# The place in SBUF of one moving operand, 64 bytes off a multiple of 512

## The chip, the cores and the metric

The kernel runs on one core of a Trainium2 chip. The metric is the device time of one execution in microseconds; the median of three runs of the kernel before is 1870.97 us (1868.31 to 1871.37).

## The reference

Cross-attention over 32 independent batches, with C = 256 channels and N = 1024 positions. In every batch

```
x_q = w_qk y (transposed),  x_k = w_qk x,  x_v = w_v x + b_v
energy    = x_q x_k                      1024 x 1024
attention = softmax(energy) over a row,
            then divided by 1e-7 + its sum over a column
x_r       = x_v attention
out       = x + relu(w_t (x - x_r) + b_t)
```

All of it is fp32.

## The kernel before, in words

The weights are folded once, in the setup: g = w_qk' w_qk, and hnT = -(w_t w_v)' as a 256 x 256 matrix. So a batch needs gx = g x, energy = y' gx, the softmax, z = x' hnT (1024 positions by 256 channels), the product of z and the attention, and w_t x added to it. To keep fp32 accuracy on fp32r products, each operand is split into a high and a low part (x_hi, x_lo, and so on), and each product is three: hi hi, hi lo, lo hi. In PSUM they add up.

TensorE's instruction stream is written out by hand: `first_pair` (line 711), three times `next_pair` (line 724), `g_block` (line 648) for gx of the next batch, the last passes of `pv_pass` (line 682), then two `z_half` (line 656) for z of the next batch. Every matmul carries its own weight load of 128 columns (LDWEIGHTS, PEld in the profile) that runs beside the matmul ahead of it. The moving operand is what streams past the loaded weights. In `matmul(dst, a, b)` the second argument is the weights, the third the moving operand.

In `z_half` the weights are 128 positions of x_hi or x_lo, which is 512 bytes in each partition, at `x_hi + 4096 kt + 512 tile`. The moving operand is `hnT_hi[:, kt, :]` or `hnT_lo[:, kt, :]`, 256 columns, 1024 bytes. Eight position tiles, two halves of the channels (kt) and three parts make 48 instructions in each batch. In the other products the moving operand has 512 columns: gx in `product` (line 599), p in `pv_pass`, x in `g_block` and `w_block` (line 666).

hnT is written twice in the whole program, at lines 576 and 577, by VectorE in the setup. ScalarE rounds z to z_hi as each half of `z_half` ends (line 282), VectorE subtracts for z_lo (line 412), and TensorE's first product of the next batch (`p1`, line 605) waits for z_lo of the first half, because it writes the bank that z was read from. The first batch has its own order (`very_first_pair`, line 698), with the two `z_half` apart.

SBUF tiles are given their places in the order of the `sb(...)` lines. All tiles from g_hi to res have rows of a multiple of 2048 bytes in a partition, so all of them begin at multiples of 2048 from each other. Behind res come small ones: biases, zeros, sums.

Of the kernel before, what the change touches and what calls it, by code (L numbers as in the profile page):

```python
# [6 lines left out]
FP32R = mybir.dt.float32r  # L7
# [3 lines left out]
P = 128  # L11
# [24 lines left out]
def xattn_kernel(nc: bass.Bass, x: bass.AP, y: bass.AP, w_qk: bass.AP, w_v: bass.AP, b_v: bass.AP,  # L36
                 w_t_T: bass.AP, b_t: bass.AP, out: bass.AP):
    B, C, N = x.shape
    KT = C // P
# [12 lines left out]
    with ctx:  # L52
        def sb(name, shape, dt=FP32):
            return ctx.enter_context(nc.sbuf_tensor(name, shape, dt))
# [2 lines left out]
            return ctx.enter_context(nc.semaphore(name))  # L57

        g_hi, g_lo = sb("g_hi", [P, KT, C], FP32R), sb("g_lo", [P, KT, C], FP32R)
        hnT_hi, hnT_lo = sb("hnT_hi", [P, KT, C], FP32R), sb("hnT_lo", [P, KT, C], FP32R)  # L60
        wtT_hi, wtT_lo = sb("wtT_hi", [P, KT, C], FP32R), sb("wtT_lo", [P, KT, C], FP32R)

        x_sb = [sb(f"x_sb{i}", [P, KT, N]) for i in range(2)]
# [16 lines left out]
        turn_buf = sb("turn_buf", [P, N])  # L80
        res = sb("res", [P, KT, N])

        bv_sb, bt_sb = sb("bv_sb", [P, KT]), sb("bt_sb", [P, KT])
        eps_wb, bias, neg_bias = sb("eps_wb", [P, KT]), sb("bias", [P, KT]), sb("neg_bias", [P, KT])
        zeros = sb("zeros", [P, C])
# [742 lines left out]
```

## Time and profile before

| | us |
|---|---|
| median of three runs | 1870.97 |
| profiled execution | 1869.64 |
| its span, first to last instruction | 1867.7 |
| TensorE (PE) busy | 1859.1 (100%) |
| weight loads (PEld) busy | 1562.4 (84%) |
| VectorE (DVE) busy | 1506.9 (81%) |
| ScalarE (ACT) busy | 1300.3 (70%) |
| GpSimd (POOL) busy | 780.5 (42%) |
| mean busy share of the DMA engines over the span, queue 1 | 15.7% |

Matmuls are pipelined, so the time from one's start to the next is shorter than what the profile gives as its duration. A step here means that time from start to start.

### The profile page before, as it was taken

The page shows a single profiled execution, that of the slowest core. Times are in us where ns is not written, and L with a number is a line of the kernel's source. Part 1 is how long each engine was busy: PE and PEld are TensorE (multiplying, and loading weights), DVE is VectorE, ACT ScalarE, POOL GpSimd, SP SyncE. Part 2 cuts the span into 40 slices and gives each one's busy share as a digit, 9 for nine tenths or more (in the row PEclk, how much of TensorE's full clock was granted, in tenths as well). Part 3 has the DMA queues.
Part 4 walks back from the last instruction along what each step waited for, and adds up shares of the span by engine and source line. Part 5 has one row for each costly group of instructions (what it writes and reads, how often), then busy time and mean ns, then how long its engine had stood idle before and what let it go on. Part 6 is the DMA issues. An engine that isn't in the chain of part 4 may idle for free.

```text
span 1867.7 us, 26374 instructions
## 1 busy us (share of the span) xinstructions
PE 1859.1 (100%) x8884; PEld 1562.4 (84%) x8884; DVE 1506.9 (81%) x2036; ACT 1300.3 (70%) x1793; POOL 780.5 (42%) x415
## 2 busy tenths in 40 slices
PE   9999999999999999999999999999999999999999
PEld 7888888888888888888888888888888888888887
DVE  6888787887877878878778788787787877877878
ACT  6677766677666776667766677766677666776664
POOL 4542444533444334444244452444533444424430
PEclk9999999999999999999999999999999999999999
DMA  3111111011120111111111111111011111111100
GB/s 107 46 46 46 68 67 64 26 45 68 67 68 25 61 49 67 68 45 45 45 67 68 53 37 45 67 68 67 23 54 59 68 67 35 55 45 68 68 12 34
DMA packets 33947, 101.92 MB, mean 55 GB/s; under 512 B 4209, under 2 KB 4977, under 8 KB 33905
## 3 DMA queue, kind: packets, MB, share of 16 engines
q1 hardware_dynamic: 33360, 101.46, 15.7%
q8 instruction: 13, 0.21, 0.0%
q14 instruction: 30, 0.24, 0.0%
q10 hardware_dynamic: 544, 0.00, 0.0%
HBM read 67.90 MB, written 33.55 MB: 54 GB/s over the span
## 4 chain that ended last, share of the span: by engine, by line
PE 96%; DVE 2%; ACT 1%; issue 0%; DMA 0%; SPq 0%; DVEq 0%
PE pv L693 36%; PE row_b L601 19%; PE row_a L601 14%; PE pv L669 9%; PE row_a L661 5%; PE row_b L661 5%; PE row_a L652 4%; PE row_b L652 4%; DVE colsum L445 0%; DMA x_sb<-x 0%; DVE p_sb L427 0%; DVE p_lo L452 0%; PE pv L661 0%; DVE gx_lo L387 0%; DVE s_part L464 0%
## 5 line engine op out<-in xcount | busy, mean ns | idle before, releaser
L201 POOL TENSOR_TENSOR y_lo<-y_raw,y_hi 128x896 fp32r<-128x896 f32 x128 | 279.1, 2202 | 567.5 <-ACT y_hi L258 378.4
L452 DVE SCALAR_TENSOR_TENSOR p_lo<-p_sb,row_inv,p_hi 128x1024 fp32r<-128x1024 f32 x256 | 329.4, 1288 | 96.7 <-ACT p_hi L304 96.7
L287 ACT ACTIVATE ev<-row_b 128x512 f32<-128x512 f32 x384 | 228.5, 595 | 195.1 <-PE row_b L601 195.1
L186 POOL TENSOR_TENSOR x_lo<-x_sb,x_hi 128x1024 fp32r<-128x1024 f32 x63 | 152.5, 2422 | 447.1 <-ACT x_hi L246 447.1
L296 ACT ACTIVATE p_sb<-p_sb,neg_max 128x1024 f32<-128x1024 f32 x256 | 295.1, 1154 | 46.8 <-DVE neg_max L427 42.7
L304 ACT ACTIVATE p_hi<-p_sb,row_inv 128x1024 fp32r<-128x1024 f32 x256 | 292.4, 1142 | 32.8 <-PE pv L693 30.7
L445 DVE SCALAR_TENSOR_TENSOR colsum<-p_sb,row_inv,colsum 128x1024 f32<-128x1024 f32 x224 | 289.6, 1293 | 8.5 <-DVE row_inv L435 0.6
L693 PE MATMUL pv<-p_lo,z_hi 128*128 128x512 f32 x1024 | 273.9, 389 | 0.5 <-DVE p_lo L452 0.5
L693 PE MATMUL pv<-p_hi,z_hi 128*128 128x512 f32 x1024 | 273.9, 389 | 0.0
L693 PE MATMUL pv<-p_hi,z_lo 128*128 128x512 f32 x1024 | 273.7, 389 | 0.0
L693 PEld LDWEIGHTS pv<-p_lo,z_hi 128*128 128x128 f32 x1024 | 192.0, 188 | 41.1 <-DVE p_lo L452 1.3
L693 PEld LDWEIGHTS pv<-p_hi,z_hi 128*128 128x128 f32 x1024 | 192.2, 188 | 40.2
L693 PEld LDWEIGHTS pv<-p_hi,z_lo 128*128 128x128 f32 x1024 | 192.2, 188 | 39.9
L427 DVE CUSTOM_DVE_ANT_0 p_sb<-row_a,ev 128x1024 f32<-128x1024 f32 x128 | 156.5, 1223 | 70.0 <-PE row_a L601 65.0
L601 PE MATMUL row_b<-gx_hi,y_hi 128*128 128x512 f32 x512 | 203.2, 397 | 3.6 <-ACT ev L287 1.8
L601 PE MATMUL row_b<-gx_lo,y_hi 128*128 128x512 f32 x512 | 199.8, 390 | 0.0
L601 PE MATMUL row_b<-gx_hi,y_lo 128*128 128x512 f32 x512 | 199.6, 390 | 0.0
L427 DVE CUSTOM_DVE_ANT_0 p_sb<-row_b,ev 128x1024 f32<-128x1024 f32 x128 | 156.5, 1223 | 10.9 <-PE row_b L601 10.8
L211 POOL TENSOR_TENSOR gx_lo<-ev,gx_hi 128x1024 fp32r<-128x1024 f32 x63 | 150.4, 2409 | 1.3 <-ACT gx_hi L276 1.3
L601 PE MATMUL row_a<-gx_hi,y_hi 128*128 128x512 f32 x384 | 150.1, 391 | 0.0
L601 PE MATMUL row_a<-gx_lo,y_hi 128*128 128x512 f32 x384 | 149.9, 390 | 0.0
L601 PE MATMUL row_a<-gx_hi,y_lo 128*128 128x512 f32 x384 | 149.8, 390 | 0.0
(128 smaller groups left out, 3592.5 us busy)
## 6 DMA issues: line engine op xcount, KB each, us to landing
x_sb<-x SPq DMA_DIRECT2D x64, 512.0 KB, 4.1
out<-res SPq DMA_DIRECT2D x62, 512.0 KB, 2.9
y_raw<-y SPq DMA_DIRECT2D x64, 256.0 KB, 3.6
y_raw<-y SPq DMA_DIRECT2D x32, 512.0 KB, 3.7
out<-res SPq DMA_DIRECT2D x4, 256.0 KB, 2.0
res<-w_qk SPq DMA_DIRECT2D x1, 256.0 KB, 3.6
res<-w_t_T SPq DMA_DIRECT2D x1, 256.0 KB, 7.3
res<-w_v SPq DMA_DIRECT2D x1, 256.0 KB, 7.4
```

The costliest lines, as they stand in the source:

```text
L186: nc.gpsimd.tensor_tensor(x_lo[par][:, kt, :], x_sb[par][:, kt, :], x_hi[par][:, kt, :].bitcast(FP32), ALU.subtract).then_inc(x_lo_done, 1)
L201: nc.gpsimd.tensor_tensor(y_lo[:, :, cols], y_raw[:, 1:8, cols], y_hi[:, :, cols].bitcast(FP32), ALU.subtract).then_inc(y_lo_done, 1)
L287: nc.scalar.activation(ev[:, to, :], bank_b, ACT.Copy, scale=scale).then_inc(b_copied, 1)
L296: nc.scalar.activation(p_sb[r][:, :], p_sb[r][:, :], ACT.Exp, scale=-1.0, bias=neg_max[:, j:j + 1], accum_out=row_sum[:, j:j + 1]).then_in ...
L304: nc.scalar.activation(p_hi[r][:, :], p_sb[r][:, :], ACT.Copy, scale=row_inv[:, j:j + 1]).then_inc(p_hi_done, 1)
L427: nc.vector.tensor_tensor_reduce(out=p_sb[r][:, :], in0=(row_a, row_b)[r][:, :], in1=ev[:, 2 * r:2 * r + 2, :].rearrange("p k n -> p (k n) ...
L445: nc.vector.scalar_tensor_tensor(out=colsum[:, :], in0=p_sb[r][:, :], scalar=inv, in1=colsum[:, :], op0=ALU.mult, op1=ALU.add).then_inc(ac ...
L452: nc.vector.scalar_tensor_tensor(out=p_lo[r][:, :], in0=p_sb[r][:, :], scalar=row_inv[:, j:j + 1], in1=p_hi[r][:, :].bitcast(FP32), op0=AL ...
L601: last = nc.tensor.matmul(dst, a[:, ya, rows_of(t)], g[:, gb, :], start=start and n == 0, stop=n == 2, skip_group_check=not start)
L661: last = nc.tensor.matmul(dst[:, i * C:(i + 1) * C], v[par][:, kt, rows_of(h * NP + i)], w[:, kt, :], start=(kt == 0 and n == 0), stop=(kt ...
L669: last = nc.tensor.matmul(pv[:, mt, cols_of(h)], w[:, kt, rows_of(mt)], v[par][:, kt, cols_of(h)], start=False, stop=(kt == KT - 1 and n = ...
L693: last = nc.tensor.matmul(pv[:, mt, cols_of(h)], z[:, j, rows_of(mt)], p[r][:, cols_of(h)], start=(t + r + n == 0), stop=(t == NP - 1 and ...
```

## The change

The two declarations of hnT move from the third line of tiles to behind res, with a tile of 112 fp32 (448 bytes in a partition) ahead of them that nothing reads or writes:

```
         g_hi, g_lo = sb("g_hi", [P, KT, C], FP32R), sb("g_lo", [P, KT, C], FP32R)
-        hnT_hi, hnT_lo = sb("hnT_hi", [P, KT, C], FP32R), sb("hnT_lo", [P, KT, C], FP32R)
         wtT_hi, wtT_lo = sb("wtT_hi", [P, KT, C], FP32R), sb("wtT_lo", [P, KT, C], FP32R)
...
         turn_buf = sb("turn_buf", [P, N])
         res = sb("res", [P, KT, N])
 
+
+        sb("gap_hnT", [P, 112])
+        hnT_hi, hnT_lo = sb("hnT_hi", [P, KT, C], FP32R), sb("hnT_lo", [P, KT, C], FP32R)
         bv_sb, bt_sb = sb("bv_sb", [P, KT]), sb("bt_sb", [P, KT])
```

448 is 512 less 64: both parts now begin 64 bytes below a multiple of 512 from the start of any block of x_hi and x_lo. The tiles between, wtT to res, move down by 4096 bytes, the small tiles behind up by 448. No instruction and no semaphore changes.

## Rows read from the trace of the kernel before

**Rows 1.** The list of cores; part 1 and part 4 of the page.
```profile
core 0: 1867.7 us, clock 0.999
PE 1859.1 (100%) x8884; PEld 1562.4 (84%) x8884; DVE 1506.9 (81%) x2036; ACT 1300.3 (70%) x1793; POOL 780.5 (42%) x415
PE 96%; DVE 2%; ACT 1%; issue 0%; DMA 0%; SPq 0%; DVEq 0%
```

**Rows 2.** The waits of PE: waited for, us in total, times, longest.
```profile
PE row_b L601 <- ACT ev L287: 1.8, 2, 1.2
```

**Rows 3.** Chain in order of time, 813 to 830 us: start, length, matmuls.
```profile
813.32 2.72 PE row_b L652 x12
...
818.76 5.44 PE pv L693 x24
824.20 2.87 PE row_b L661 x24
```

**Rows 4.** Timeline of PE, 823 to 831 us: start, duration, matmul.
```profile
824.04 0.28 PE L661 MATMUL row_b<-hnT_hi,x_hi 128*128 128x256 f32 x1
824.15 0.28 PE L661 MATMUL row_b<-hnT_lo,x_hi 128*128 128x256 f32 x1
...
829.79 0.40 PE L601 MATMUL row_b<-gx_hi,y_hi 128*128 128x512 f32 x1
830.02 0.40 PE L601 MATMUL row_b<-gx_lo,y_hi 128*128 128x512 f32 x1
830.26 0.39 PE L601 MATMUL row_b<-gx_hi,y_lo 128*128 128x512 f32 x1
830.49 0.40 PE L669 MATMUL pv<-x_hi,wtT_hi 128*128 128x512 f32 x1
830.72 0.39 PE L669 MATMUL pv<-x_hi,wtT_lo 128*128 128x512 f32 x1
830.95 0.39 PE L669 MATMUL pv<-x_lo,wtT_hi 128*128 128x512 f32 x1
```

**Rows 5.** An early stretch: its busy times, granted clock (PEclk) and PE's timeline.
```profile
18.20:20.80 2.60, 2.57 (x6) 2.11 (x7) 2.56 (x3) 1.68 (x3) 1.30 (x2) 0.52 0.00 0
19.16 0.63 PE L601 MATMUL row_b<-gx_hi,y_lo 128*128 128x512 f32 x1
19.59 0.63 PE L601 MATMUL row_a<-gx_hi,y_hi 128*128 128x512 f32 x1
```

**Rows 6.** Setup products: PE's timeline, then durations by line (min/median/max ns).
```profile
14.09 1.89 PE L792 MATMUL pv<-res 128*128 128x256 f32 x8
15.81 0.95 PE L796 MATMUL pv<-bv_sb,res 128*128 128x1 f32 x8
L792 PE MATMUL pv<-res x8: 377/379/379, 14.1 to 15.6; 128*128 128x256 f32 x8
L796 PE MATMUL pv<-bv_sb,res x8: 167/250/250, 15.8 to 16.5; 128*128 128x1 f32 x8
```

**Rows 7.** Line 661: durations of its instructions (min/median/max ns), with their counts.
```profile
L661 PE MATMUL row_b<-hnT_hi,x_hi x248: 277/283/385, 74.4 to 1805.6; 128*128 128x256 f32 x124
...
L661 PE MATMUL pv<-hnT_hi,x_hi x16: 277/283/283, 22.6 to 30.1; 128*128 128x256 f32 x16
```

**Rows 8.** Timeline of PE, 323 to 325 us, behind a late product.
```profile
323.90 0.40 PE L601 MATMUL row_b<-gx_lo,y_hi 128*128 128x512 f32 x1
324.14 0.40 PE L601 MATMUL row_b<-gx_hi,y_lo 128*128 128x512 f32 x1
```

**Rows 9.** The two halves of a block: busy PE, PEld, DVE, ACT, POOL; PEclk, DMA, GB/s.
```profile
824.04:826.91 2.87, 2.87 (x26) 2.87 (x24) 2.80 (x4) 0.72 (x1) 2.87 (x2) 1.00 0.97 336
826.91:829.79 2.88, 2.88 (x27) 2.88 (x25) 2.23 (x2) 1.02 (x1) 2.88 (x3) 1.00 0.01 2
```

**Rows 10.** Timeline of PEld, from the start of the block at 824.04 us.
```profile
824.04 0.19 PEld L661 LDWEIGHTS row_b<-hnT_lo,x_hi 128*128 128x128 f32 x1
```

**Rows 11.** Timeline of DVE around the same block, with idle time and its releaser.
```profile
828.17 1.22 DVE L412 TENSOR_TENSOR z_lo<-row_b,z_hi 128x1024 fp32r<-128x1024 f32 x1 [0.25 <-ACT z_hi L282]
```

More of the change, by code:

```diff
@@ L59, in xattn_kernel @@
         g_hi, g_lo = sb("g_hi", [P, KT, C], FP32R), sb("g_lo", [P, KT, C], FP32R)
-        hnT_hi, hnT_lo = sb("hnT_hi", [P, KT, C], FP32R), sb("hnT_lo", [P, KT, C], FP32R)
         wtT_hi, wtT_lo = sb("wtT_hi", [P, KT, C], FP32R), sb("wtT_lo", [P, KT, C], FP32R)
@@ L81, in xattn_kernel @@
         res = sb("res", [P, KT, N])
+        sb("gap_hnT", [P, 112])
+        hnT_hi, hnT_lo = sb("hnT_hi", [P, KT, C], FP32R), sb("hnT_lo", [P, KT, C], FP32R)
         bv_sb, bt_sb = sb("bv_sb", [P, KT]), sb("bt_sb", [P, KT])
```

## The prediction

> **What bounds the kernel now.** I read the list of cores first: one core, span 1867.7 us at clock 0.999. The profiled execution took 1869.64 us, so 1.9 us lie around the span, and the three timed runs have their median at 1870.97, 1.33 above it; sums below are made against 1869.64. Part 1 of the page has TensorE busy for 100% of the span, and the chain of waits runs through it for 96% [rows 1]. Its table of waits is nearly empty: the longest entry is 1.8 us in two waits [rows 2]. So TensorE is fed all the time, and only the pace of its own instructions can move the end. The view for a pace is the chain in order of time, where a piece divided by its count is the step from one start to the next [rows 3]: products of 512 columns go 12 in 2.72 and 24 in 5.44 us, 226.7 ns each; the 256-column products of line 661 go 24 in 2.87 us, 119.6 ns, and behind the first of a block they settle at (829.79 - 824.15) / 47 = 120.0 ns [rows 4].
>
> What would the columns alone need? In an early stretch the granted clock is 0.52, so nearly all of it at the lower level, 1.2 GHz, and 512-column products start 0.43 us apart, which is 512 / 1.2 = 426.7 ns with nothing on top [rows 5]. One column a cycle at 2.4 GHz is then 213.3 ns for 512 and 106.7 ns for 256. Both shapes therefore show the same excess at full clock, 226.7 - 213.3 = 13.3 and 120.0 - 106.7 = 13.3 ns: it belongs to the instruction, not to its columns. Each instruction has one weight load of 128 columns beside it, and at half pace the excess is gone; it is gone again for the fp32 products of line 792, 256 columns in (1.89 - 0.379) / 7 = 216 ns, about two cycles a column [rows 6]. I read it as the two reads of SBUF, the moving operand's and the next weights', getting in each other's way when the moving read runs at full pace.
>
> **The change part by part.** Every tile from wtT on goes down by 4096 bytes (hnT's two parts of 2048), a multiple of 512, and the small tiles behind the result go up by 448. Distances between all large tiles other than hnT change by multiples of 4096 or not at all. The rows show that such distances don't matter: pairs as different as g with x (line 652) and z with p (line 693) have the same 226.7 ns [rows 3]. These edits I cost at nothing: no instruction, wait or DMA is added, and hnT is written once, in two setup instructions. The small tiles are one-column scalars and sums of VectorE and ScalarE, which TensorE's empty table of waits keeps off the path [rows 2], and zeros, which meets only itself in the products at start and end. I have no row that prices their place and give them 0.
>
> What is left is one distance. In line 661 hnT is the moving operand and the 128 columns of x_hi or x_lo, 512 bytes in a partition, are the weights. All start at multiples of 512 from each other today; afterwards hnT starts 64 bytes, 16 columns, lower. The products concerned are 6 x 248 + 3 x 16 = 1536 [rows 7], where row_b's and the first batch's forms stand, the three on row_a having the same count, 48 in each of 32 batches. One block takes 829.79 - 824.04 = 5.75 us [rows 4], 32 of them 184 us, 9.8% of the span. One ns a step is 1.5 us, 0.08%.
>
> That the place can matter is in the same rows. The steps are not a constant of the shape. The first product of a block starts 0.11 us before the second, all others 0.12 [rows 4], and the shortest of the first form took 277 ns where the median is 283 [rows 7]. Behind the block the 512-column steps are 0.23, 0.24, 0.23, 0.23, 0.23 before they settle [rows 4]. After a late product in another place a step of 0.24 follows [rows 8]. So the excess runs from 6 or 7 ns to some 27 ns (240 - 213.3), by how the load and the stream stand to each other when they meet, and settles at 13.3 where all start on multiples of 512. It is no neighbour's doing: the first half of the block ran with DMA at 0.97 and VectorE busy 2.80 us, the second with 0.01 and 2.23, and they took 2.87 and 2.88 us [rows 9].
>
> Bounds of the new step. Below: the stream alone, 106.7 ns; weight loads alone, in line 796 where a product has one column, go (0.95 - 0.25) / 7 = 0.10 us apart [rows 6], so they allow as much. That is -13.3 ns. Above: the excess doubled as in the 0.24 step, +13.3 ns; the far end is the stream held to the load's pace through the whole load, 128 columns at 1.2 instead of 2.4 GHz, 53 ns of excess, +40 ns. Which value: the nearest row is the first product of the same block, same operands and shape, 6 ns shorter. The reason for the sign: the load of the next weights starts with the product or just behind it (824.04 both) [rows 10], so the stream is ahead of it and, at twice its pace, comes round on it near the end of the load, if places repeat after 512 bytes. Beginning 64 bytes lower puts that meeting 32 cycles later, and less of it is left. I take 6 ns off 32 x 47 = 1504 steps (the first of each block has it already): 9.0 us.
>
> What is late next? The first product behind the block needs z_lo of the first half. VectorE ends it at 828.17 + 1.22 = 829.39, and the product starts at 829.79: 0.40 us of cover [rows 11]. With 24 x 6 = 0.14 us off either half, z_lo comes 0.14 earlier (VectorE idles 0.25 ahead of it) and the product 0.28: 0.26 stays. At -13.3 ns it would be 0.32 and 0.64, z_lo could come only 0.25 earlier, and the cover is used up to 0.01; I'd expect no more than 0.1 us a batch, 3 us, from that. At the forecast it costs nothing. The unsettled steps behind a block are 27 ns above 5 x 226.7 in sum, 0.8 us over 31 batches, and I leave them.
>
> Sum: 1869.6 - 9.0 = 1860.6 for the profiled execution, 1862 for the median.
>
> **The rivals.** *No change* (the excess is not a matter of place). What would be seen: 0.12 everywhere in the block again, 1871 us. For it: the excess is the same 13.3 ns in every pairing of tiles [rows 3, 4], as a fixed cost of a load beside a full-speed stream would be, and places might repeat after 64 bytes, so that the shift is none. Against: steps that differ at one shape and one distance [rows 4, 7, 8]. The same time comes out if the allocator does not put hnT where the diff says. By the Trainium skill, "TensorE: Matmul & The Clock Gate", section "Step-by-step: what each phase is for", loading the next weights takes no read bandwidth from the running product, as there are two independent read ports; by that rule the shift can do nothing and the time is 1871. The trace does not quite agree: the excess vanishes when the stream runs at half pace [rows 5, 6]. I give it 0.22.
>
> *Slower: the stream starts behind the load.* Place: the same 1504 steps. If the load's reads begin within 16 columns of the stream's start, hnT's 64 bytes put the stream behind the load, it meets it in the first columns and is held there instead of at the end. It decides at a lead of 64 bytes. Price: +13.3 ns a step (the 0.24 of [rows 8]) is 20 us, 1891 us; held through the whole load it is +40 ns, 60 us, 1931. For it: the start of the stream and that of the load are nearly one in the records, so the lead is not known from them. Against: the order above, and that the 13.3 ns is far from the 53 that a stream held from the start would show. 0.22: 0.15 for the first price, 0.07 for the second.
>
> *More than half goes.* The meeting is avoided and the step falls to 107 to 111 ns: 9 to 13.3 ns by 1504, 13.5 to 20 us, less up to 3 for z_lo: 1854 to 1857. For it: 216 for 213.3 in line 792, so little else is on top. Against: no row at this shape below 0.11. 0.14.
>
> **How the numbers follow.** The forecast (a step of 111 to 117 ns, 1857 to 1866, named 1862) has 0.42. Faster by over 0.2%, 3.7 us, about what a measurement of this kernel can tell from no change, is the forecast with "more than half": 0.56. Within 0.2%: 0.22. Slower: 0.22. The range for 8 in 10 takes in the forecast, most of "more than half", no change, and the lower part of the slower case: 1855 to 1886; outside lie some 0.03 below and 0.16 above. The likeliest case alone has 1857 to 1866.
>
> **What would show it.** Right: in the timeline of a block, starts 0.11 apart throughout; the median of line 661's products at 277 and not 283 ns; chain pieces of 24 near 2.73 us; lines 601, 652, 669 and 693 unchanged at 226.7 ns; no new row of z_lo in TensorE's waits. Wrong: 283 ns again (no change), or 290 and above (held at the start). If line 652 or 693 moves, the premise that multiples of 512 don't matter falls; if the step falls and the span doesn't, a wait has taken it, first of all the one for z_lo.

## The result, and the profile after

The changed kernel takes 1866.77 us (median of 22 runs, 1864.67 to 1868.13) against 1870.12 us for the kernel before in its 22 runs: a ratio of 0.9981, 95% interval 0.9976 to 0.9987. It is 3.4 us faster, where 9.0 us were forecast. The time lies in the stated range and moved the way that was forecast; the gain itself, 3.4 us or 0.18%, is just inside the 0.2% (3.7 us) that had been given to no change.

A line of the kernel after is two higher than the same line before: 663 is 661, 603 is 601, 654 is 652, 671 is 669, 695 is 693. In the experiments the numbers move with the edits; a chain piece of 24 or 25 on `pv` is p's products, pieces of 24 on `row_b` and `row_a` are the two halves of the z block, the 48 products of line 661. First the list of cores and the two rows of the page that answer to [rows 1].

```profile
core 0: 1863.6 us, clock 0.999
PE 1854.7 (100%) x8884; PEld 1558.8 (84%) x8884; DVE 1507.3 (81%) x2036; ACT 1300.1 (70%) x1793; POOL 778.8 (42%) x415
PE 96%; DVE 2%; ACT 1%; DMA 0%; issue 0%; SPq 0%; DVEq 0%
```

The span is 4.1 us shorter, TensorE's busy time 4.4 us and that of its weight loads 3.6 us; VectorE, ScalarE and GpSimd stay within 2 us of where they were. TensorE still sets the end. The chain of waits in order of time (start, length, matmuls) shows where the time went; it answers to [rows 3].

```profile
814.09 2.72 PE row_a L654 x12
816.81 5.44 PE pv L695 x24
822.25 2.83 PE row_b L663 x24
825.08 2.83 PE row_a L663 x24
```

Products of 512 columns have the 226.7 ns of before. A half of the z block takes 2.83 instead of 2.87 and 2.88 us. TensorE's timeline of the same block (start, duration) answers to [rows 4].

```profile
822.09 0.28 PE L663 MATMUL row_b<-hnT_hi,x_hi 128*128 128x256 f32 x1
822.21 0.28 PE L663 MATMUL row_b<-hnT_lo,x_hi 128*128 128x256 f32 x1
...
827.74 0.39 PE L603 MATMUL row_b<-gx_hi,y_hi 128*128 128x512 f32 x1
827.97 0.39 PE L603 MATMUL row_b<-gx_lo,y_hi 128*128 128x512 f32 x1
828.20 0.39 PE L603 MATMUL row_b<-gx_hi,y_lo 128*128 128x512 f32 x1
828.42 0.39 PE L671 MATMUL pv<-x_hi,wtT_hi 128*128 128x512 f32 x1
828.65 0.39 PE L671 MATMUL pv<-x_hi,wtT_lo 128*128 128x512 f32 x1
828.88 0.39 PE L671 MATMUL pv<-x_lo,wtT_hi 128*128 128x512 f32 x1
```

The reader is to see three things. The block's 48 steps take 827.74 - 822.09 = 5.65 us, 117.7 ns each, where they took 5.75; 0.10 us in each of 32 batches is 3.2 us. The first product, which was 0.11 us ahead of the second before, is 0.12 like the others. And the five steps behind the block, 1.16 us in [rows 4], take 1.14: they are settled from the first, 0.02 us by 31 batches, 0.6 us. That is 3.8 us together, between the 3.4 of the medians and the 4.1 of the profiled spans.

One block of the same run is different. It is the one at the end of the first batch, which had to wait for gx_lo as it began (weight load, then products; [0.25 ...] is idle time and its releaser):

```profile
74.19 0.19 PEld L663 LDWEIGHTS row_b<-hnT_hi,x_hi 128*128 128x128 f32 x1 [0.25 <-DVE gx_lo L389]
...
78.29 0.28 PE L663 MATMUL row_a<-hnT_hi,x_lo 128*128 128x256 f32 x1
...
79.65 0.28 PE L663 MATMUL row_a<-hnT_hi,x_lo 128*128 128x256 f32 x1
```

Twelve steps in 79.65 - 78.29 = 1.36 us: 113.3 ns, next to the 114 that had been forecast, at the same distance and in the same instructions. The durations say the same for the whole run: shortest 276 ns, median 281, where [rows 7] has a median of 283.

```profile
L663 PE MATMUL row_b<-hnT_hi,x_hi x248: 276/281/374, 74.2 to 1801.5; 128*128 128x256 f32 x124
```

So at 64 bytes below there are two settled steps, 113.3 and 117.7 ns, and by the starts in the trace 30 of the 31 blocks sit on the worse one. The first experiments ask whether it is the distance that counts and how; the later ones, what chooses between the two.

### The profile page after: what moved, and what is told of

It reads as the page before. It is cut to its first block, busy times and chain, and to the rows that moved or that the text cites. A ratio compares the mean times of both kernels' runs of the same rounds, so it can differ in the third digit from the quotient of the medians.

```text
span 1863.6 us, 26374 instructions
## 1 busy us (share of the span) xinstructions
PE 1854.7 (100%) x8884; PEld 1558.8 (84%) x8884; DVE 1507.3 (81%) x2036; ACT 1300.1 (70%) x1793; POOL 778.8 (42%) x415
## 4 chain that ended last, share of the span: by engine, by line
PE 96%; DVE 2%; ACT 1%; DMA 0%; issue 0%; SPq 0%; DVEq 0%
PE pv L695 36%; PE row_b L603 19%; PE row_a L603 14%; PE pv L671 9%; PE row_b L663 5%; PE row_a L663 5%; PE row_a L654 4%; PE row_b L654 4%; DVE colsum L447 0%; DMA x_sb<-x 0%; DVE p_lo L454 0%; DVE p_sb L429 0%; PE pv L663 0%; DVE gx_lo L389 0%; DVE turn_buf L482 0%
```

## The experiments

Each kernel was timed in rounds with the kernel before, except e11 and e12, which had one run each. A distance is that of the moving operand's start from its weights' start, in bytes above a multiple of 512; the change has 448.

**The place alone, e1_no_gap.** hnT behind the result, the gap left out.

```
-        sb("gap_hnT", [P, 112])
```

> hnT behind the result as in the change, but without the gap: it begins at a multiple of 512 from x's blocks again. Theory A (the distance to the weights counts, and only within 512 bytes): line 661's step is back at 120.0 ns, the time at 1870 us, a ratio of 1.000. Theory B (the gain is from the small tiles or from the other place, not from the 64 bytes): step 117.7 ns, about 1867 us. Theory C (the distances of the other tiles, shifted by 4096, count): anything other than 1870 with line 661 at 120.

Measured: 1870.96 us, ratio 1.0002 (0.9992 to 1.0011), and the halves of the block at 2.87 and 2.88 us again.

```profile
824.48 2.87 PE row_b L663 x24
827.36 2.88 PE row_a L663 x24
```

The move and the shift of the tiles between by 4096 are worth nothing; the gap, with the 64 bytes that it gives hnT, is the change.

**The distance or the place itself, e7_front_gap.** The kernel before, with one more line:

```
+        sb("gap_all", [P, 112])
         g_hi, g_lo = sb("g_hi", [P, KT, C], FP32R), sb("g_lo", [P, KT, C], FP32R)
```

> The kernel before with a gap of 448 bytes ahead of all tiles: every tile begins 64 bytes below a multiple of 512 from its old place, hnT and x's blocks at a multiple of 512 from each other. Theory A2 (the distance counts): step 120.0 ns, 1870 us, ratio 1.000. Theory H (the place of the moving operand itself counts, not its distance to the weights): step 117.7 ns and 1867 us or, as all moving operands are shifted, less.

Measured: 1870.0 us, ratio 1.000 (0.999 to 1.001). Every operand is 64 bytes off its old place and nothing happens: the distance counts, not the place. The small tiles move too, but with everything else; that their shift against the other tiles gives nothing is seen in e14 below, where they stand 512 higher than before and the gain is there all the same, and in e3 and e4, where they are shifted by 384 and 256 and no gain comes.

**Other distances, e2_plus_64, e3_minus_128, e4_256, e5_minus_32.** The change with other gaps: 16, 96, 64 and 120 columns of fp32.

```
-        sb("gap_hnT", [P, 112])
+        sb("gap_hnT", [P, 16])
```

> hnT begins 64 bytes above a multiple of 512 from x's blocks. Theory A: the stream comes round on the load 32 cycles earlier and more of the meeting is left: the step rises from 120 to about 127 ns, 1504 x 6.7 = 10 us, 1880 us. Theory D (any start off the multiple of 512 breaks the pattern by the same small amount): step 117.7 ns and 1867 us, as with 64 below. Theory E (places repeat after 64 bytes, or the distance does not count): 120 ns and 1870 us.

> hnT begins 128 bytes below a multiple of 512. Theory A: if the stream's lead is over 128 bytes, less of the meeting is left than at 64 below: a step of 112 to 117 ns, 1858 to 1867 us; if the lead is shorter, the stream starts behind the load and is held: 127 ns or more, 1880 us or more, up to 160 ns and 1930 us. Theory D: 117.7 ns, 1867 us. Theory E: 120 ns, 1870 us.

> hnT begins 256 bytes off a multiple of 512, half way. Theory A: the stream comes round on the load in the middle of it and is held for the second half: 128 columns less half, about 27 ns of excess instead of 13, a step of 133 ns, 20 us, 1890 us. Theory D: 117.7 ns, 1867 us. Theory E: 120 ns, 1870 us.

> hnT begins 32 bytes below a multiple of 512. So far 64 below and 64 above gave line 661 a step of 117.5 to 117.8 ns, 128 below 119.9 in a pattern of 117.6, 120 and 122, and 256 the 120.0 of the kernel before. Theory A2 (the distance to the weights counts, places repeat after 256 bytes, and a line's worth of shift already takes the two reads apart): step 113 to 117.7 ns, 1860 to 1867 us. Theory G (only 64 and its odd multiples count, as the reads go in pieces of 64 bytes, and 32 leaves both in the same piece half the time): step 119 to 120 ns, 1869 to 1871 us.

Measured: 64 above 1866.83 us, ratio 0.998 (0.997 to 0.999); 128 below 1870.32 us, 0.9998 (0.9988 to 1.0007); 256 1870.94 us, 1.000 (0.9991 to 1.001); 32 below 1867.56 us, 0.9986 (0.9977 to 0.9996). The first half of one block in the chain of each, in this order:

```profile
823.34 2.83 PE row_b L663 x24
```

```profile
825.05 2.88 PE row_b L663 x24
```

```profile
824.20 2.87 PE row_b L663 x24
```

```profile
823.53 2.84 PE row_b L663 x24
```

This takes the forecast's reason for the sign away. By it the stream at 64 above had to meet the load earlier and lose, to a step of 127 ns; it gains as much as at 64 below. One part of the gain differs: the five steps behind the block, which settle at once in the change, take 830.00 - 828.84 = 1.16 us in e2, as before. And 256 gives the pieces of the kernel before, so the places that matter repeat after 256 bytes, not only after 512, as far as this one distance shows it. What is left of theory A is that the distance counts.

**Other products, e9_p_minus_64 and e10_all_minus_64.** In e9 a gap of 112 columns stands ahead of p's tiles and hnT is where it was; in e10 there are such gaps ahead of x, gx and p, and hnT stands behind the result.

```
+        sb("gap_p", [P, 112])
         p_sb = [sb(f"p_sb{i}", [P, N]) for i in range(2)]
```

> The kernel before with a gap of 448 bytes ahead of p's tiles: p, the moving operand of line 693's 3072 products of 512 columns, begins 64 bytes below a multiple of 512 from z, its weights. hnT stays at its old place, and line 661's step should stay at 120.0 ns. Theory A2: the excess of line 693 falls as line 661's did, by 2.3 ns or more from 226.7, 3072 x 2.3 = 7 us, 1863 us or below. Theory I (only in line 661, where the weight load is as long as the stream, does the distance count): line 693 stays at 226.7 ns, 1870 us.

> Gaps ahead of x, gx and p, and hnT behind the result: each product's moving operand (x, gx, p, hnT) begins 64 bytes below a multiple of 512 from its weights (g and wtT, y, z, x). Theory A2: 2.3 ns or more off each of 8832 products, 20 us, 1850 us or below. Theory I: line 661 alone gains, 1867 us. If the first product behind each change of operands meets worse than before, some 0.01 us a batch and place come back on top.

Measured: e9 1893.41 us, ratio 1.0125 (1.0108 to 1.0141); e10 1899.41 us, 1.0159 (1.0142 to 1.0176). Both theories were wrong: the same 64 bytes that help the z block make the 512-column products slower. Chain pieces of e9:

```profile
828.34 5.60 PE pv L694 x24
833.94 2.87 PE row_b L662 x24
```

and of e10, where line 656 is g's products and 665 the z block:

```profile
825.77 2.80 PE row_b L656 x12
831.36 5.58 PE pv L697 x24
836.95 2.73 PE row_b L665 x24
839.68 2.72 PE row_a L665 x24
```

p's products go from 226.7 to 5.60 / 24 = 233.3 ns, 6.7 ns by 3072, which is 20 of e9's 23 us. In e10 the 512-column products of every line stand at about that step, and the z block, entered from them, has 2.72 / 24 = 113.3 ns. That is the second sign that the entry decides, what the block is entered from: distance and block are those of the change.

**Is there a better distance for 512 columns? e11_mixed_a and e12_mixed_b.** One gap ahead of each family, and hnT behind the result, so that one run shows several distances.

> One look at several distances at once, each product family with its own distance between moving operand and weights, in bytes above a multiple of 512: x to g 128, x to wtT 64, gx to y 96, p to z 32, hnT to x 96. Measured so far: 512-column products 226.7 ns at 0 and 233.3 ns at 448; line 661's products 120.0 at 0 and 256, 117.7 at 448 and 64, 119.9 at 384, 118.3 at 480. Theory A2 (places repeat after 256 bytes, and the settled step is a matter of the distance): the wtT products show 233.3 as the same 64 either way did in line 661, and the others one value each between 220 and 240 ns, held throughout the kernel. Theory J (512-column products have one best distance, 0, and lose by the same 6.7 ns at any other): 233.3 in all of them.

> As the run before with other distances: x to g 32, x to wtT 160, gx to y 224, p to z 128, hnT to x 32. Theory A2: x to g takes the step that p to z had at 32 in the run before, p to z that which x to g had at 128; a distance at which a 512-column product falls below 226.7 ns would be worth 3072 ns or more a ns saved in p's products. Theory J: 233.3 ns in all of them. For line 661 at 32: 118 ns by A2, as at 32 below.

Measured: 1909.33 and 1903.57 us, against 1869.99 for a run of the kernel before beside them. p's passes at 32 in e11 and at 128 in e12, each with the z block behind them:

```profile
836.23 5.60 PE pv L698 x24
841.83 2.87 PE row_b L666 x24
```

```profile
833.13 5.60 PE pv L698 x24
838.73 2.80 PE row_b L666 x24
```

233.3 ns at both, and the other families stand at about that, too (12 of line 657 in 2.79 and 2.80 us, at 128 and 32). Theory J holds for the distances tried, with one run for each set: 512 columns are best at 0 and lose some 6 to 7 ns at the others; 256 was not tried for them. Line 661's product, with 256 columns, has 119.6 to 120 ns at 96 and 116.7 at 32.

**What chooses between 117.7 and 113.3? e13_split_256, e15_split_384_128, e16_split_128_384.** The changed kernel, with the last product ahead of each block, of p's columns 512 to 1023, issued as two. Nothing in the block changes, only what it is entered from.

```
-                            pv_pass(b, NP - 1, r, n)
+                            pv_pass(b, NP - 1, r, n, split=(256, 256) if r == 1 and n == 2 else ())
...
+                        for width in (split if mt == KT - 1 and h == NH - 1 and split else (BANK,)):
+                            cols = slice(at, at + width)
```

> The changed kernel with the last product of pv_pass ahead of each z_half block split into two of 256 columns: one weight load more and some 13 ns in each of 31 batches, 0.4 us, and another standing of stream to load at the block's entry. Theory K (the entry decides between two settled steps): the block settles at 113.3 instead of 117.7 ns with a chance of about a half, and then 31 x 48 x 4.4 = 6.5 us go, 1861 us; if it enters on the other one, 1867 us. Theory L (the block itself decides): 117.7 ns, 1867 us in this run and in the two with other splits.

> As e13 with the split at 384 and 128 columns. The 128-column product is shorter than the weight load beside it (107 ns against 53), so the split costs some 60 ns a batch, 2 us. Theory K: 113.3 or 117.7 ns by the entry, 1862 or 1868 us. Theory L: 117.7 ns, 1868 us.

> As e13 with the split at 128 and 384 columns. Costs as e15, 2 us. Theory K: 113.3 or 117.7 ns by the entry, 1862 or 1868 us; if all three splits settle at 117.7, theory K has no support. Theory L: 117.7 ns, 1868 us.

Measured: e13 1861.22 us, ratio 0.9951 (0.9934 to 0.9967); e15 1862.96 us, 0.9961 (0.9947 to 0.9975); e16 1862.87 us, 0.9962 (0.9948 to 0.9976). Chain pieces of e13, and a duration row of its second half:

```profile
815.94 5.45 PE pv L699 x25
821.39 2.74 PE row_b L663 x24
824.12 2.72 PE row_a L663 x24
L663 PE MATMUL row_a<-hnT_hi,x_hi x248: 276/276/281, 77.8 to 1801.3; 128*128 128x256 f32 x124
```

The passes ahead of the block have one product more, 25, and take 5.45 instead of 5.44 us, the 13 ns of one more excess. The block settles at 113.3 ns within a few products, in nearly every batch (the median is 276 ns now). All three splits do it; the second halves of e15 and e16:

```profile
825.46 2.72 PE row_a L663 x24
```

```profile
823.44 2.72 PE row_a L663 x24
```

Theory K is shown: at one distance there are two settled steps, and the entry chooses. e13 is 0.5% faster than the kernel before and the best here; its interval lies below the change's.

**The parts, e14_hi_64_lo_0.** hnT_hi at 448, hnT_lo at 0.

```
+        hnT_hi = sb("hnT_hi", [P, KT, C], FP32R)
+        sb("gap_lo", [P, 16])
+        hnT_lo = sb("hnT_lo", [P, KT, C], FP32R)
```

> The changed kernel with hnT_lo moved up by 64 bytes: hnT_hi begins 64 bytes below a multiple of 512 from x's blocks, hnT_lo at a multiple. Theory L (the block's own distances decide): the step is a new one, between 113 and 120 ns, 1860 to 1870 us. Theory K alone: two of three products at 64 below, a step of (2 x 117.7 + 120) / 3 = 118.5 ns, 1868 us, the same kind of pattern.

Measured: 1865.78 us, ratio 0.9977 (0.9967 to 0.9987).

```profile
822.52 2.83 PE row_b L665 x24
825.34 2.83 PE row_a L665 x24
L665 PE MATMUL row_a<-hnT_lo,x_hi x248: 280/282/284, 77.5 to 1804.7; 128*128 128x256 f32 x124
L665 PE MATMUL row_a<-hnT_hi,x_lo x248: 277/278/281, 77.6 to 1804.9; 128*128 128x256 f32 x124
```

The mean step is 117.7 to 117.9 ns, as with both parts shifted, though a third of the products are back at distance 0. The single steps are not those of the change: the medians here are 282 and 278 ns, where the change has 281 in all of its products. So theory K's 118.5 did not come; a new pattern, as theory L has it, did, but with the mean of the change. Why is open, and the run does not tell the two theories apart. It does show that a block's step is not the sum of what each product would take by its own distance.

**The split alone, e17_split_only.** The kernel before with the split of e13.

> The kernel before, hnT at its old place, with the split of e13 (the last product ahead of the block in two of 256 columns). Theory K (two settled steps are a matter of the distance of 64, and the entry chooses between them): the block stays at 120.0 ns whatever its entry, the split costs 0.4 us, 1870.7 us. Theory M (the split alone moves the block to 113.3): 48 x 31 x 6.7 = 10 us less, 1860 us.

Measured: 1871.08 us, ratio 1.0005 (0.9995 to 1.0014).

```profile
820.21 5.45 PE pv L697 x25
825.66 2.88 PE row_b L661 x24
828.54 2.88 PE row_a L661 x24
```

At distance 0 the block is at 120.0 ns, with another entry too, and so is e9's, which is entered from products of 233.3 ns (2.87 us above). The 113.3 needs both, the distance and the entry.

## Why the prediction was right and wrong

**What bounds the kernel, and where the change acts: held.** TensorE's pace set the end, only line 661's steps and those just behind them moved, and no wait took their place. z_lo ends at 827.41 (row below) and the first product behind the block starts at 827.74, 0.33 us of cover where 0.40 were [rows 11]; TensorE's table of waits has a single wait for z_lo, 0.6 us, in the first of these batches; before it was 0.3 us, once.

```profile
826.18 1.23 DVE L414 TENSOR_TENSOR z_lo<-row_b,z_hi 128x1024 fp32r<-128x1024 f32 x1 [0.21 <-ACT z_hi L284]
```

**The edits costed at nothing: held**, by runs: the move and the shift by 4096 by e1, the small tiles' shift by e14, e3 and e4, a shift of everything by e7.

**The excess is the weight load and the stream in each other's way: what the runs show is that the distance between the two operands moves the step** (e1 and e7 against the change, e9), which a cost of the load alone would not. That the partner is the weights, and no other tile, is borne out by e10: there hnT stands at 448 from x as in the change, but at other distances from g, z and p, and the step is one of the two of the change. No run moves the weights alone. How the two meet inside is not shown. The premise that the excess belongs to the instruction and not to its columns holds where all stand at multiples of 512; at 448 the excess is 117.7 - 106.7 = 11.0 or 113.3 - 106.7 = 6.6 ns for 256 columns and 233.3 - 213.3 = 20.0 ns for 512.

**The term of the sum that failed: 6 ns off a step.** It was measured at 120.0 - 117.7 = 2.3 ns; 1504 x 2.3 is 3.5 us where the sum had 9.0. The row behind it, the first product of a block at 0.11 us and 277 ns [rows 4, 7], was a passing step on the way to a settled one, and I read it as the step that the block would keep. A step of 113.3 ns, next to the 114 that I forecast, is real, and e13 has it, but that it lies so near is luck: the row that I took it from is no settled step, and the block as it stands settles on the other one. What the rows of before held and I did not draw on is that steps depend on what came ahead: the five unsettled ones behind the block were in the same group.

**The reason for the sign failed.** A stream ahead of the load that comes round on it near its end should lose at 64 above (e2: it gains the same), gain or be held at 128 below (e3: neither), and lose at 256 (e4: the old 120.0). That the change was faster bears out no part of that reason.

**The unsettled steps behind the block** were left at 0.8 us; in the change they are gone, and 0.6 us of the gain is theirs. At 64 above they stay.

**The rivals.** *No change* has the time within its bound, 0.18 to 0.19% for 0.2%, but not the mechanism: the ratio's interval, 0.9976 to 0.9987, leaves out 1, and the step went from 120.0 to 117.7 ns. Its rule, that of the Trainium skill, "TensorE: Matmul & The Clock Gate", section "Step-by-step: what each phase is for", is that loading the next weights takes no read bandwidth from the running product. The runs do not bear out that the two reads leave each other alone: with no instruction changed, and of these products only p's distance from its weights, p's products went from 226.7 to 233.3 ns (e9). *Slower* did not come in line 661, but the same 64 bytes made a 512-column product slower: e9 takes 1.25% longer. It is 6.7 ns a step, not the 13.3 or 40 of that rival, and whether by its mechanism is not shown. *More than half goes* did not come at any distance tried, since the best settled step, 113.3 ns, is still 6.7 above 106.7.

## What to carry to other kernels

Where matmuls follow each other without a gap, divide chain pieces by their counts before asking about waits: a step of a few per cent above columns divided by the clock can hang on how far apart in SBUF the moving operand and the next weights begin, and on the one product ahead of the run, with everything else in the code the same. Such a distance is to be tried for each shape by itself, as what gives 2% in one product costs 3% in another. And a step seen once, at the start of a run of equal products, is not yet a step that the run settles at: look for it in the middle of a block before it goes into a sum.

## What the runs showed of the hardware that was not expected

At one distance and one shape a run of products can have two settled steps, 113.3 and 117.7 ns, kept over the rest of a 48-product block; splitting the one product ahead of it moved 30 blocks from the one to the other (e13 against the change).

The steps that stay the same from product to product are whole multiples of 6.67 ns, 16 columns at 2.4 GHz: 113.3 is 17 of them, 120.0 is 18, 226.7 is 34 and 233.3 is 35; 117.7 fits three to 53. Where the products of a block take turns at different steps, as in e14 and e5, only the mean is given here, and it need not be such a multiple: 2.84 / 24 = 118.3 ns at 32 below. This is arithmetic on the measured steps; its cause is open, as is why, of the distances tried, 512 columns are best at 0 and 256 columns are not.
